# One fused transformer block on one core: a new order of work at the start, between the two attentions and in the last batch

## The chip, the cores and the metric

The kernel runs on 1 core of one Trainium2 chip. The core's engines work from their own instruction queues and wait for each other through semaphores: TensorE (PE in the profile, with PEld for its weight loads), VectorE (DVE), ScalarE (ACT), GpSimd (POOL) and SyncE (SP), which only issues DMAs here. The metric is the device time of one execution in microseconds; of the kernel before it is 650.85 us, the median of three runs from 650.26 to 653.42 us.

## The reference

Eight batches of 56 tokens with 128 features (`x`) attend twice to eight contexts of 1500 rows (`ctx`). Cut to what matters:

```python
x = x + tanh(g_xattn[0]) * attention0(layernorm(x), ctx)    # 16 heads of 8, softmax over 1500 keys, biases, Wo
x = x + tanh(g_ffn[0]) * ffn0(layernorm(x))                  # weights rounded to -1, 0, 1; relu; 128 -> 512 -> 128
x = x + tanh(g_xattn[1]) * attention1(ctx, layernorm(x))     # 8 heads of 64
x = x + tanh(g_ffn[1]) * linear8(layernorm(x))               # rows and weights rounded to 8 bits, then scaled back
# attention1: xn = layernorm(ctx)*gamma+beta; ln = layernorm(latents)*gamma_l+beta_l; q = ln@Wq
#   keys = [rotary(xn@Wk), ln@Wk], values = [xn@Wv, ln@Wv]: 1500 + 56 of them; softmax; @Wo
# linear8: s = max|row|/127; round(row/s) clipped to -128..127; (rows @ w.T) * s * w_scale + bias
```

All of it is in fp32 here, or in pairs of fp16 numbers (a high part and the rest) that stand for fp32.

## The kernel before

The program is written by hand for each engine; no scheduler moves anything. The order on an engine is the order of its code, and tables of short names at the top of the file (`START`, `PRE`, `EARLY`, `LATE`, `ACT_EARLY`, ...) give the order of the pieces within a batch. Five stages follow each other.

**Start.** The 448 tokens are normalised and turned, and batch 0's context is turned (jobs T0 to T2, PE transposes), multiplied to keys (K0 to K2) and values (V0 to V2); the queries of all batches are made. Then come 24 pieces of scores (`max_piece`, 112 x 500 each, line 1067), of which VectorE takes the maximum of each row (line 441), since the softmax subtracts a maximum that is fed back as rows (`max_rows`, N0 to N3, with a diagonal built by GpSimd). The T and K jobs of batch 1 stand ahead of these pieces and between them. After the last of the rows the first scores of the attention proper (line 1089) can start.

**Attention 0.** For each of eight batches, 12 chunks of 125 keys: scores (1089), exponential on ScalarE (1462), sums of the probabilities with values and ones (1105), some chunks added up by GpSimd first (870); between the chunks the next batches' jobs and pieces. In the last batch (`batch_a(..., left=0)`) ScalarE normalises one chunk of batch 0's context after each exponential for the second attention (`xhat_c`, line 1443), PE forms two small products at chunk 4 (`gsum` and `kb`, lines 1177 and 1182) from sums and splits that VectorE prepares (lines 566 to 572), and VectorE rounds the weights of the two small networks (`round_clip`; `sc3` for the last one).

**Between the attentions.** `normalise_a` of the last batch (lines 514 to 525), the output projection of all batches (1231), a residual and a normalisation of the tokens (`norm_tokens`), the ternary network (1249, 1255), another residual and two normalisations at once, the queries of attention 1 (1267). Beside it the first context's keys are drawn: a 128 x 500 product in a ring of two banks (`prep_c`, K00 to K32, line 1145), rotated by VectorE (`rotate_c`, 597, two instructions each), the halves swapped by four DMAs of SP (`swap_halves`, 782) and added by GpSimd (`add_c`, 916). The scores of attention 1 (`scores_c`, 1297) wait for two of these sums each.

**Attention 1.** For each batch four score blocks (S0 to S3), exponentials (1518), transposes of the probabilities (T.., line 1318, all through the one bank `misc`), 13 sums (P0 to P12, line 1332) for each half of the heads, a scaling (R, 1342) and, on VectorE, `finish_c` (615), which GpSimd merges into `pxa` (928). EARLY of a batch holds the sums of the batch before, LATE its own first half. Beside it the next batch's keys are drawn.

**Tail.** After the last merge the values' projection of all eight batches (1390, into four banks, copied by VectorE at 688), the output projection (1398), the residual (690), the normalisation, the rounding (693 to 701), a transpose (1024), the 8-bit product (1405), four vector instructions over all tokens (706 to 709) and one store (814).

PE takes its instructions in order, so one that waits holds back all that stand behind it; the same holds for each other engine and for SP's DMAs.

## Time and profile before

| | |
|---|---|
| median of three runs | 650.85 us (650.26 to 653.42) |
| the profiled execution's own time | 654.19 us |
| its span, first to last instruction | 652.4 us |
| mean granted TensorE clock | 0.938 |
| PE busy / share of the span | 566.0 us / 87% |
| DVE | 465.4 us / 71% |
| ACT | 334.8 us / 51% |
| POOL | 367.9 us / 56% |
| HBM read, written | 16.42 MB, 0.23 MB |

The profiled execution lies 3.3 us above the median, and 1.8 us of it are outside the span. The busy times are means over five stages with different limits: where PE is busy nine tenths of the time it paces the work, and where it is not, the chain of waits has to be followed instruction by instruction. The granted clock is 1.00 at 2.4 GHz and 0.50 at 1.2 GHz.

### The profile page before, as it was taken

Reading aid. Unit: us, or ns where it says so; the run is one execution under the profiler, and the core shown is the slowest. Engines: PE = TensorE matmul, PEld = TensorE weight load, DVE = VectorE, ACT = ScalarE, POOL = GpSimd, SP = SyncE. Lnnn points to the kernel's source line nnn. Section 1 sums busy time; section 2 is a strip of 40 time slices with the busy share of each in tenths; the row PEclk is TensorE's granted clock in tenths of the full one; section 3 lists DMA queues with packets and bytes.
Section 4 is the critical chain, followed back from the end, with each engine's and each line's share of the span. In section 5 each row is a group of like instructions: output and inputs, shape, how many; then the busy total and the mean of one; then the engine's idle time right before and its main releaser. Section 6 shows DMA issues by size and latency. Waiting matters only on the chain.

```text
span 652.4 us, 11097 instructions
## 1 busy us (share of the span) xinstructions
PE 566.0 (87%) x4197; PEld 355.6 (55%) x4197; DVE 465.4 (71%) x909; ACT 334.8 (51%) x655; POOL 367.9 (56%) x280
## 2 busy tenths in 40 slices
PE   4879999999999999778588989989898998989881
PEld 3426464655555454444245756667575765766651
DVE  4683889898889799785688768768586667763125
ACT  2514565555655555555156765655565665535400
POOL 5024655657566667651468767583957658494200
PEclk9957999999999999797799999989899998989986
DMA  3542513130404040112364544425343533332000
GB/s 115 128 114 50 145 61 74 47 86 34 107 14 120 11 108 1 48 31 76 84 154 97 143 96 111 120 56 142 94 102 89 143 95 70 77 91 48 1 0 14
DMA packets 20359, 52.16 MB, mean 80 GB/s; under 512 B 6152, under 2 KB 10057, under 8 KB 20243
## 3 DMA queue, kind: packets, MB, share of 16 engines
q1 hardware_dynamic: 19872, 51.33, 30.5%
q8 instruction: 33, 0.54, 0.4%
q10 hardware_dynamic: 434, 0.13, 0.1%
q14 instruction: 20, 0.16, 0.1%
HBM read 16.42 MB, written 0.23 MB: 26 GB/s over the span
## 4 chain that ended last, share of the span: by engine, by line
PE 58%; DVE 11%; issue 10%; POOL 7%; DMA 6%; SPq 4%; ACT 3%; POOLq 0%; DVEq 0%; ACTq 0%
PE banks L1332 10%; PE banks L1145 7%; PE banks L1105 6%; PE banks L1067 6%; PE banks L1318 6%; DMA ctx_nat<-in_ctx 5%; PE banks L1297 5%; POOL arena L916 4%; PE banks L1051 4%; SPq L722 4%; PE banks L1089 4%; DVE arena L597 3%; DVE arena L441 3%; PE banks L1048 3%; PE banks L1342 2%
## 5 line engine op out<-in xcount | busy, mean ns | idle before, releaser
L597 DVE SCALAR_TENSOR_TENSOR arena<-banks,arena 128x500 f32<-128x500 f32 x192 | 129.7, 732 | 46.5 <-POOL arena L916 22.4
L441 DVE TENSOR_REDUCE arena<-banks 112x1 f32<-112x500 f32 x192 | 123.9, 674 | 37.4 <-PE banks L1067 36.5
L916 POOL TENSOR_TENSOR arena<-arena 128x1500 f32<-128x1500 f32 x32 | 99.3, 3102 | 39.8 <-DMA arena<-arena 38.4
L870 POOL TENSOR_TENSOR arena<-arena 125x896 f32<-125x896 f32 x48 | 100.2, 2088 | 36.3 <-ACT arena L1462 34.9
L1546 ACT ACTIVATE arena<-banks 125x448 f32<-125x448 f32 (+1 forms) x112 | 57.8, 516 | 97.2 <-PE banks L1318 95.5
L1332 PE MATMUL banks<-arena 125*128 125x224 f32 x384 | 95.7, 363 | 0.9 <-DVE arena L615 0.9
L1462 ACT ACTIVATE arena<-banks 125x896 f32<-125x896 f32 x96 | 87.7, 913 | 11.0 <-PE banks L1089 10.3
L606 DVE TENSOR_REDUCE arena<-banks 120x2 f32<-120x1500 f32 (+1 forms) x32 | 56.9, 1778 | 32.7 <-PE banks L1297 26.4
L1067 PE MATMUL banks<-arena 96*112 96x500 f16 x192 | 74.5, 422 | 2.0 <-DVE arena L441 1.5
L1145 PE MATMUL banks<-arena,wk_hi 128*128 128x500 f16 x192 | 59.2, 390 | 17.1 <-DVE arena L597 14.3
L1318 PEld LDWEIGHTS banks<-ident,arena 120*125 120x125 f32 (+1 forms) x416 | 59.2, 188 | 24.8 <-issue 9.3
L1318 PE MATMUL banks<-ident,arena 120*125 120x120 f32 (+1 forms) x416 | 69.2, 287 | 3.7 <-ACT arena L1546 3.7
L1332 PEld LDWEIGHTS banks<-arena 125*128 125x128 f32 x384 | 68.7, 196 | 6.4 <-ACT tmp L1550 1.2
L859 POOL TENSOR_TENSOR arena<-ident_h,arena 112x448 f16<-112x448 f16 x32 | 29.8, 932 | 56.6 <-DVE arena L454 56.6
L1105 PE MATMUL banks<-arena 125*32 125x224 f32 x768 | 58.2, 373 | 3.7 <-ACT arena L1462 3.7
L1518 ACT ACTIVATE arena<-banks,arena 120x750 f32<-120x750 f32 (+1 forms) x64 | 57.2, 901 | 0.0
L1089 PE MATMUL banks<-arena 128*125 128x224 f16 x384 | 55.1, 267 | 0.4 <-ACT arena L1430 0.4
L1089 PEld LDWEIGHTS banks<-arena 128*125 128x125 f16 x384 | 44.6, 140 | 14.1 <-issue 5.9
L1297 PE MATMUL banks<-arena 64*56 64x375 f32 (+2 forms) x512 | 47.6, 486 | 3.8 <-issue 1.8
L1067 PEld LDWEIGHTS banks<-arena 96*112 96x112 f16 x192 | 25.0, 133 | 42.6 <-DVE arena L441 22.9
L1443 ACT ACTIVATE ctx_nat<-ctx_nat,arena 125x128 f32<-125x128 f32 x96 | 41.3, 484 | 2.6 <-POOL arena L888 2.6
L904 POOL TENSOR_TENSOR arena<-ctx_nat,rows 125x1536 f32<-125x1536 f32 x8 | 27.5, 3442 | 25.7 <-PE banks L1332 25.7
(183 smaller groups left out, 808.7 us busy)
## 6 DMA issues: line engine op xcount, KB each, us to landing
arena<-arena SPq DMA_DIRECT2D x128, 187.5 KB, 3.4
arena<-arena SPq DMA_DIRECT2D x96, 93.8 KB, 2.2
ctx_nat<-in_ctx SPq DMA_DIRECT2D x8, 672.0 KB
ctx_nat<-in_ctx SPq DMA_DIRECT2D x5, 750.0 KB
arena<-in_ctx SPq DMA_DIRECT2D x2, 750.0 KB
ctx_nat<-in_ctx SPq DMA_DIRECT2D x3, 250.0 KB
arena<-arena SPq DMA_DIRECT2D x2, 375.0 KB, 9.5
arena<-in_cos SPq DMA_DIRECT2D x1, 750.0 KB, 4.6
```

The lines of the kernel that those rows point to most:

```text
L441: dve.tensor_reduce(max3[0:112, k // 3, k % 3:k % 3 + 1], bank[0:112, 0:NB], AX.X, ALU.max)\
L597: ins = dve.scalar_tensor_tensor(out=to, in0=bank, scalar=kb[:, a:a + 1], in1=table_j[:, cols_j], op0=ALU.add, op1=ALU.mult)
L870: pool.tensor_tensor(psum[0:KP], pt[0][0:KP] if k == 1 else psum[0:KP], pt[c % RING_P][0:KP], ALU.add).then_inc(pooled, 1)
L916: pool.tensor_tensor(kr[b.s][:, a, 0:S], kr[b.s][:, a, 0:S], us[a % 2], ALU.add)\
L1067: pe.matmul(banks_of[k % len(banks_of)][0:112, 0:NB], qb[b.s][0:96, g, m * 112:(m + 1) * 112], ks[b.s][0:96, g, j * NB:(j + 1) * NB], star ...
L1089: mm = pe.matmul(st_bank[c % 2][0:KP, g // 2, (g % 2) * GQ:(g % 2 + 1) * GQ], ks[b.s][:, g, c * KP:(c + 1) * KP], qb[b.s][:, g, :], start= ...
L1105: mm = pe.matmul(acc[32 * g:32 * g + 32, min(w, 1) * GQ:(min(w, 1) + 1) * GQ], ones[0:KP, 0:32] if w else val[b.s][0:KP, c, 32 * g:32 * g ...
L1145: mm = pe.matmul(bank[:, 0:NB], w[:, cols_a], v[:, j * NB:(j + 1) * NB], start=(n == 0), stop=(n == 2))
L1297: mm = pe.matmul(score4[64 * c:64 * c + Q, 2 * r + k, 0:keys], q1[rows, a, b.n * Q:(b.n + 1) * Q], kr[b.s][rows, a, start:start + keys], s ...
L1318: mm = pe.transpose(misc[0:n, k * ROWS:(k + 1) * ROWS], prob[u % 2][0:ROWS, r, at:at + n], ident[0:ROWS, 0:ROWS])
L1332: mm = pe.matmul(acc[:, half * QUAD:(half + 1) * QUAD], xn[b.s][0:KP, c, :] if c < NC else lat_nat[0:Q, b.n, :], prob_t[0:KP, h, c, :] if ...
L1462: act.activation(pt[c % RING_P][0:KP], st_bank[c % 2][0:KP, :, 0:448], ACT.Exp).then_inc(exp_done, 1)
```

## The change

**Start.** PE runs 40 transposes of the identity before its first job and 20 more before T2; their result is not used. Of batch 1's jobs only the order moves: T0 to T2 and K0 to K2 now stand between the pieces, and VectorE takes the low parts of the keys in other places among its maxima. PE from the third T job of batch 0 on; `ctx_nat0` and `ctx_nat1` are the contexts of batches 0 and 1, `w0` the weights, 112x500 a piece. Before:

```order
L1045 MATMUL banks<-ident,ctx_nat0 128x125 x8
L1204 MATMUL banks<-ones,arena 96x1 x4
L1051 MATMUL banks<-arena,w0 128x500 x3
L1199 MATMUL banks<-nrm_t,arena 96x448 x4
L1048 MATMUL banks<-w0,arena 125x128 x12
L1045 MATMUL banks<-ident,ctx_nat1 128x125 x12
L1051 MATMUL banks<-arena,w0 128x500
L1067 MATMUL banks<-arena 112x500 x6
L1051 MATMUL banks<-arena,w0 128x500
L1067 MATMUL banks<-arena 112x500 x6
```

The same place on PE in the changed kernel, from the second group of identity transposes on:

```order
L1261 MATMUL banks<-ident 128x128 x20
L1111 MATMUL banks<-ident,ctx_nat0 128x125 x4
L1274 MATMUL banks<-ones,arena 96x1 x4
L1117 MATMUL banks<-arena,w0 128x500 x3
L1269 MATMUL banks<-nrm_t,arena 96x448 x4
L1114 MATMUL banks<-w0,arena 125x128 x12
L1133 MATMUL banks<-arena 112x500 x4
L1111 MATMUL banks<-ident,ctx_nat1 128x125 x4
L1133 MATMUL banks<-arena 112x500 x2
L1111 MATMUL banks<-ident,ctx_nat1 128x125 x8
L1133 MATMUL banks<-arena 112x500 x2
L1117 MATMUL banks<-arena,w0 128x500
```

The four first pieces follow batch 0's values at once; batch 1's transposes and its first key product, which stood ahead of them, come after four, six and eight pieces.

**The last batch of attention 0.** `xhat_c` begins after the third exponential instead of the first, and the last two exponentials are followed by two chunks each (`XHAT_AT`). On VectorE the rounding of the last weights (`sc3` and what follows it) moves ahead of the wait for `kb`, and the third low part (`x_lo_c(..., 2)`) stands right behind `normalise_a` and no longer behind the first token normalisation.

**Between the attentions.** PE draws K00 ahead of the output projection, K11 after the ternary network, and runs 88 identity transposes in eight groups (`keep_busy`). GpSimd computes the first power before it multiplies the context by gamma, and that multiplication now waits for the normalised tokens. VectorE's rotations (two `SCALAR_TENSOR_TENSOR arena<-banks,arena` each) are spread over the chain of tokens. VectorE from the bias of the ternary network (`tok<-rows`) to the split of the latents (the CAST); `nrm` is the normalised tokens, `nrm_t` their transpose. Before:

```order
L408 SCALAR_TENSOR_TENSOR tok<-rows,tg,tok 112x512
L597 SCALAR_TENSOR_TENSOR arena<-banks,arena 128x500 x6
L413 SCALAR_TENSOR_TENSOR tok<-banks,tg,tok 112x512
L391 BN_STATS stats<-tok 112x6 x4
L394 BN_AGGR mv<-stats 112x2 x4
L398 TENSOR_SCALAR var<-mv 112x4
L402 TENSOR_SCALAR nrm<-tok,mv,rstd 112x128 x4
L597 SCALAR_TENSOR_TENSOR arena<-banks,arena 128x500 x2
L637 TENSOR_SCALAR nrm_t<-banks,cols 128x448
L639 CAST arena<-nrm_t 128x448
```

The same place on VectorE in the changed kernel:

```order
L428 SCALAR_TENSOR_TENSOR tok<-rows,tg,tok 112x512
L618 SCALAR_TENSOR_TENSOR arena<-banks,arena 128x500 x2
L433 SCALAR_TENSOR_TENSOR tok<-banks,tg,tok 112x512
L409 BN_STATS stats<-tok 112x6 x4
L412 BN_AGGR mv<-stats 112x2 x4
L416 TENSOR_SCALAR var<-mv 112x4
L618 SCALAR_TENSOR_TENSOR arena<-banks,arena 128x500 x2
L422 TENSOR_SCALAR nrm<-tok,mv,rstd 112x128 x4
L618 SCALAR_TENSOR_TENSOR arena<-banks,arena 128x500 x2
L700 TENSOR_SCALAR nrm_t<-banks,cols 128x448
L618 SCALAR_TENSOR_TENSOR arena<-banks,arena 128x500 x6
L705 CAST arena<-nrm_t 128x448
```

The rotation of the second key block's last third (K12), which stood ahead of `nrm_t`, is now the first of the three behind it; the first third moves into the wait for GpSimd's power, and two thirds of the third block move ahead of the CAST.

**The last batch of attention 1 and the tail.** The tokens of batches 0 to 5 (three of four tiles) are projected (V0 to V3 into the ring's banks, O), normalised, rounded, turned (Y), multiplied (L) and stored beside the last batch's work; for batches 6 and 7 the same chain (one tile) follows at the end, with a store of its own. The last batch has own tables (`END`, `ACT_END`): its fourth score block's transposes use four banks instead of `misc`, the sums of its second half go to `ring[1]` (Q0 to Q12), and VectorE instead of GpSimd joins its last half. The rounding keeps one clip where the product is turned (`clip_out`), and bias and scales are applied earlier. PE's last rows before:

```order
L1332 MATMUL banks<-arena 128x224 x3
L1342 MATMUL banks<-nrm_t,ones 128x448
L1332 MATMUL banks<-arena,raw 128x224
L1332 MATMUL banks<-arena 128x224 x12
L1332 MATMUL banks<-arena,raw 128x224
L1342 MATMUL banks<-arena,ones 128x448
L1390 MATMUL banks<-arena,w1v_sb 64x448 x8
L1398 MATMUL banks<-w1o_sb,arena 112x128 x16
L1024 MATMUL banks<-ident,nrm 128x112 x4
L1405 MATMUL banks<-w3t,nrm_t 112x128 x4
```

PE's last rows in the changed kernel (1494 is `sum_last`, 1486 the 8-bit product, 1470 and 1478 the two projections):

```order
L1494 MATMUL banks<-arena 128x224 x3
L1486 MATMUL banks<-w3t,arena 112x128 x3
L1494 MATMUL banks<-arena 128x224 x6
L1470 MATMUL banks<-arena,w1v_sb 64x112 x4
L1494 MATMUL banks<-arena 128x224
L1428 MATMUL banks<-arena,ones 128x448
L1494 MATMUL banks<-arena 128x224 x2
L1494 MATMUL banks<-arena,raw 128x224
L1470 MATMUL banks<-arena,w1v_sb 64x112 x4
L1478 MATMUL banks<-w1o_sb,arena 112x128 x4
L1090 MATMUL banks<-ident,nrm 128x112
L1486 MATMUL banks<-w3t,arena 112x128
```

After the last sum there remain half of the heads' projection for two batches, one tile's output projection, one transpose and one product. The diff, cut to its core:

```diff
+XHAT_AT = {2: [0], 3: [1], 4: [2], 5: [3], 6: [4], 7: [5], 8: [6], 9: [7], 10: [8, 9], 11: [10, 11]}
...
+END = [["S1", "V0", "V1", "T00", "P0", "P1", "T01", "P2", "P3", "T02", "V2", "V3", "S2", "P4", "P5", "T10", "P6",
...
+DONE = 3
...
+        hid_out = [kr0[:, :, 0:112 * DONE], kr0[:, :, 800:912]]
+        turned_out = [kr0[:, 0, 400:400 + 112 * DONE], kr0[:, 1, 400:512]]
+        step_out = [kr0[0:112, 2, 400:400 + D * DONE].rearrange("p (t d) -> p t d", t=DONE),
+                    kr0[0:112, 3, 400:400 + D].rearrange("p (t d) -> p t d", t=1)]
+        tiles_out = [range(DONE), range(DONE, T)]
...
-            def norm_tokens(k, src, name=None, twice=False):
-
-                for t in range(T):
+            def norm_tokens(k, src, name=None, twice=False, beside=None, tiles=range(T)):
...
+                if beside:
+                    beside()
                 dve.wait_ge(rstd_ready, k + 1)
...
-            maxima(batch_a_of(0), 0, 4)
+            maxima(batch_a_of(0), 0, 8)
             k_lo_a(batch_a_of(1), 0)
...
+            step(dve.tensor_reduce(sc3[:, 0:1], raw[:, 2, 0:D], AX.X, ALU.max, apply_absolute_value=True))
...
                 x_lo_c(Batch(0, 0), w)
-            step(dve.tensor_reduce(sc3[:, 0:1], raw[:, 2, 0:D], AX.X, ALU.max, apply_absolute_value=True))
...
             normalise_a(batch_a_of(B - 1))
+            x_lo_c(Batch(0, 0), 2)
...
+            def heads_out(a):
+                dve.wait_ge(pe_part, part[f"v{a}"])
+                tick(dve.tensor_copy(hid_out[0][:, a, :], ring[a % 2][:, 0:112 * DONE]), f"v{a}")
...
+                norm_tokens(3 + k, tok, tiles=tiles, beside=beside)
...
+                step(dve.tensor_scalar(nrm[:, cut, :], nrm[:, cut, :], ROUND, -128.0, ALU.subtract, ALU.max),
+                     f"nrm{3 + k}")
...
+            def clip_out(k, name, bank):
+                dve.wait_ge(pe_part, part[name])
+                step(dve.tensor_scalar(turned_out[k], bank[:, 0:112 * len(tiles_out[k])], 127.0, None, ALU.min),
+                     f"nrm_t{3 + k}")
...
+            def put_out(k, name, bank):
+                tiles = tiles_out[k]
+                cut = slice(tiles[0], tiles[-1] + 1)
+                dve.wait_ge(pe_part, part[name])
+                for i, t in enumerate(tiles):
+                    ins = dve.scalar_tensor_tensor(out=step_out[k][:, i, :], in0=bank[0:112, i * D:(i + 1) * D],
+                                                   scalar=amax[0:112, T + t:T + t + 1], in1=ws_row[0:112, :],
+                                                   op0=ALU.mult, op1=ALU.mult)
+                step(ins)
+                step(dve.tensor_tensor(tok[:, cut, :], tok[:, cut, :], step_out[k], ALU.add), f"out{k}")
...
             norm_tokens(1, tok, "nrm1")
-            x_lo_c(first, 2)
+            dve.wait_ge(rope_in, 2 * SEG)
+            rotate_c(first, 0, 0)
...
+            norm_tokens(2, tok, "nrm2", twice=True, beside=lambda: rotate_c(first, 1, 0))
...
+            max_c(b, 1)
+            for a in range(NP1):
+                heads_out(a)
+            max_c(b, 2)
+            max_c(b, 3)
+            finish_c(o, 1, turn_at(b, EARLY, "R"))
+            tokens_out(0, "proj1", ring[0])
+            clip_out(0, "tok3", ring[0])
             finish_c(b, 0, turn_at(b, LATE, "R"))
-            finish_c(b, 1, turn_at(b, LATE, "R") + 1)
...
+            put_out(0, "lin", ring[0])
+            dve.wait_ge(pe_part, part["w0"])
+            tick(dve.tensor_copy(hid_out[1][:, 0:2, :], ring[0][:, 0:224].rearrange("p (a q) -> p a q", a=2)), "w0")
+            finish_c(b, 1, turn_at(b, LATE, "R") + 1, ring[1])
...
-            step(dve.tensor_scalar(nrm[:], nrm[:], ROUND, None, ALU.subtract))
-            step(dve.tensor_scalar(nrm[:], nrm[:], -128.0, 127.0, ALU.max, ALU.min), "nrm3")
-            dve.wait_ge(pe_part, part["tok3"])
-            step(dve.tensor_copy(nrm_t[:], banks[:, 1, 0:448]), "nrm_t3")
-            dve.wait_ge(pe_part, part["lin"])
-            t3 = tmp[0:112, :].rearrange("p (t d) -> p t d", t=T)
-            step(dve.tensor_tensor(t3, banks[0:112, 2, :].rearrange("p (t d) -> p t d", t=T), scale, ALU.mult))
-            step(dve.tensor_tensor(t3, t3, on_tokens(ws_row[0:112, :]), ALU.mult))
-            step(dve.tensor_tensor(t3, t3, on_tokens(rows[0:112, 6, :]), ALU.add))
...
+            step(dve.tensor_tensor(pxa[:, 4:8].rearrange("p (c r) b q -> p r c b q", r=2)[:, :, :, B - 1, :],
+                                   one, two, ALU.add), "joined")
+            dve.wait_ge(pe_part, part["w1"])
+            tick(dve.tensor_copy(hid_out[1][:, 2:4, :], banks[:, 4, 0:224].rearrange("p (a q) -> p a q", a=2)), "w1")
+            tokens_out(1, "proj2", banks[:, 5, :])
+            clip_out(1, "tok4", banks[:, 6, :])
+            put_out(1, "lin2", banks[:, 7, :])
...
-            sp.wait_ge(vec, at_vec["out"])
-            sp.dma_start(out_tok, tok[:]).then_inc(out_in, SEG)
-            sp.wait_ge(out_in, SEG)
+            for k, tiles in enumerate(tiles_out):
+                sp.wait_ge(vec, at_vec[f"out{k}"])
+                cut = slice(tiles[0], tiles[-1] + 1)
+                sp.dma_start(out_tok[:, cut, :], tok[:, cut, :]).then_inc(out_in, SEG)
+            sp.wait_ge(out_in, 2 * SEG)
...
-            for h in range(2):
-                merge_c(Batch(B // 2 - 1, 1), h)
-
-            powers(3, T)
+            powers(3, DONE)
+            merge_c(Batch(B // 2 - 1, 1), 0)
+            powers(4, T, DONE)
...
-            for use, (n, what) in enumerate(START[:13]):
+            for use, (n, what) in enumerate(START[:9]):
+                if use in (0, 2):
+
+                    for _ in range((40, 0, 20)[use]):
+                        pe.transpose(start_bank[2][:, 0:D], ident[:], ident[:])
...
+                    for what in {3: ("T0",), 5: ("T1", "T2"), 7: ("K0",), 9: ("K1",), 13: ("K2",)}.get(k, ()):
+                        job(second, what, START.index((1, what)))
...
+            def keep_busy(bank, n):
+
+                for _ in range(n):
+                    pe.transpose(banks[:, bank, 0:D], ident[:], ident[:])
+
             prep_c(first, "X2")
+            prep_c(first, "K00")
+            keep_busy(5, 14)
...
+            keep_busy(7, 8)
...
-                elif f:
-                    prep_c(first, f"K1{f - 1}")
+                elif f == 1:
+                    prep_c(first, "K10")
+            prep_c(first, "K11")
+            keep_busy(5, 16)
             prep_c(first, "K12")
+            keep_busy(5, 8)
             transpose_tokens(banks[:, 5, :], 2).then_inc(pe_part, 1)
+            keep_busy(4, 8)
...
+                own = b.n == B - 1 and u == 3
+                if not (own or b.first and u + q == 0):
                     pe.wait_ge(t_free, use)
+                bank = banks[:, 4 + q, :] if own else misc
...
+            def sum_last(c):
+
+                if c in (0, 6, 8, 10, 12):
...
+                mm = pe.matmul(ring[1][:, (c >= NC // 2) * QUAD:((c >= NC // 2) + 1) * QUAD],
...
+                    elif what == "O":
+                        pe.wait_ge(vec, at_vec["v3"])
+                        project_out(ring[0], 0).then_inc(pe_part, 1)
+                    elif what == "Y":
+                        transpose_tokens(ring[0], 3, tiles_out[0]).then_inc(pe_part, 1)
+                    elif what == "L":
+                        linear(ring[0], 0)
...
+            pe.wait_ge(vec, at_vec["joined"])
+            project_heads(lambda a: banks[:, 4, (a - 2) * 112:(a - 1) * 112], range(4, 8), slice(2 * DONE, B))
+            pe.wait_ge(vec, at_vec["w0"])
+            project_out(banks[:, 5, :], 1, (0, 1))
+            pe.wait_ge(vec, at_vec["w1"])
+            project_out(banks[:, 5, :], 1, (2, 3)).then_inc(pe_part, 1)
+            transpose_tokens(banks[:, 6, :], 4, tiles_out[1]).then_inc(pe_part, 1)
+            linear(banks[:, 7, :], 1)
...
+                    for v in XHAT_AT.get(c, ()) if not left else ():
+                        xhat_c(Batch(0, 0), [v])
```

## Rows read from the trace of the kernel before

**Rows 1.** Stretches by engine: start:end, length, busy (instructions), clock, DMA share, GB/s.
```profile
50.20:264.00 213.80, 201.41 (x1852) 117.51 (x1852) 178.49 (x458) 120.80 (x178) 131.04 (x85) 0.99 0.24 65
264.00:344.90 80.90, 59.83 (x418) 33.89 (x417) 59.67 (x104) 37.54 (x71) 41.16 (x21) 0.85 0.29 80
589.10:624.50 35.40, 30.99 (x201) 22.51 (x200) 7.27 (x6) 14.24 (x35) 9.61 (x16) 1.00 0.09 23
624.50:652.40 27.90, 11.43 (x61) 7.36 (x60) 12.62 (x33) 0.54 (x1) 1.67 (x2) 0.71 0.03 8
```

**Rows 2.** Timeline of the start: start us, us, engine, line, operation, [idle before <-releaser].
```profile
7.63 1.07 PE L1045 MATMUL banks<-ident,ctx_nat 125*128 125x125 f32 x4 [7.63 <-DMA ctx_nat<-in_ctx]
...
14.09 4.98 PE L1051 MATMUL banks<-arena,w 128*128 128x500 f32 x6
18.90 3.17 PE L1199 MATMUL banks<-nrm_t,arena 128*96 128x448 f32 x8
...
21.91 2.78 PE L1048 MATMUL banks<-w,arena 128*125 128x128 f32 x24
...
28.18 2.44 DVE L441 TENSOR_REDUCE arena<-banks 112x1 f32<-112x500 f32 x4 [3.85 <-PE banks L1067]
...
35.99 2.04 PE L1051 MATMUL banks<-arena,w 128*128 128x500 f32 x2 [0.44 <-ACT arena L1430]
...
50.25 1.01 PE L1089 MATMUL banks<-arena 128*125 128x224 f16 x4 [0.44 <-ACT arena L1430]
```

**Rows 3.** Timeline of attention 0's last batch and of its end.
```profile
267.31 0.49 ACT L1443 ACTIVATE ctx_nat<-ctx_nat,arena 125x128 f32<-125x128 f32 x1 [2.64 <-POOL arena L888]
...
268.68 4.60 POOL L870 TENSOR_TENSOR arena<-arena 125x896 f32<-125x896 f32 x2 [1.47 <-ACT arena L1462]
...
271.57 1.73 DVE L572 TENSOR_TENSOR arena<-cols,arena 128x1 f16<-128x1 f32 x1
...
275.29 0.38 PE L1177 MATMUL banks<-amax,ones 128*128 128x2 f32 x2
...
285.97 0.54 ACT L1486 ACTIVATE arena<-banks 128x448 f32<-128x448 f32 x1 [0.62 <-PE banks L1105]
...
288.15 0.62 DVE L514 TENSOR_TENSOR arena<-arena,table 128x448 f32<-128x448 f32 x1
...
290.86 1.36 PE L1231 MATMUL banks<-w,arena 128*112 128x128 f32 x8 [4.38 <-DVE arena L525]
```

**Rows 4.** DMA issues from 290 to 300: KB each, us from issue to landing.
```profile
arena<-in_sin SPq DMA_DIRECT2D x1, 750.0 KB, 6.0
```

**Rows 5.** Timeline between the attentions.
```profile
299.59 0.62 DVE L623 COPY nrm_t<-banks 128x448 f32<-128x448 f32 x1 [1.76 <-PE banks L1024]
...
300.36 5.67 PE L1249 MATMUL banks<-nrm_t,w1t 128*128 128x448 f32 x8 [0.81 <-DVE nrm_t L623]
...
316.50 1.38 DVE L597 SCALAR_TENSOR_TENSOR arena<-banks,arena 128x500 f32<-128x500 f32 x2
...
323.35 3.36 POOL L916 TENSOR_TENSOR arena<-arena 128x1500 f32<-128x1500 f32 x1 [3.45 <-DMA arena<-arena]
```

**Rows 6.** Timeline of the last batch and the tail.
```profile
595.10 2.84 POOL L916 TENSOR_TENSOR arena<-arena 128x1500 f32<-128x1500 f32 x1 [4.44 <-DMA arena<-arena]
...
626.53 4.70 PE L1390 MATMUL banks<-arena,w1v_sb 128*64 128x448 f32 x16 [2.03 <-POOL arena L928]
...
631.16 3.75 PE L1398 MATMUL banks<-w1o_sb,arena 128*112 128x128 f32 x32
...
637.30 1.02 POOL L830 TENSOR_TENSOR rstd<-var,neg_half 128x4 f32<-128x4 f32 x1 [10.82 <-DVE var L398]
...
649.47 0.36 SPq L814 DMA_DIRECT2D out<-tok  x1
```

**Rows 7.** Timeline around a rise of the clock.
```profile
292.01 1.91 PE L1238 MATMUL banks<-ident,raw 128*128 128x128 f32 x8
```

**Rows 8.** PE alone around it: start:end, length, busy (instructions), clock, DMA share, GB/s.
```profile
294.00:296.00 2.00, 1.49 (x6) 0.74 0.97 405
```

227 lines of the change are left out of this document (137 added, 90 removed), and 4 rows, old and new, of the table END.

## The prediction

> **What bounds the kernel now.** I read the stretches by engine first, then the timelines of the three places that the change touches. In the long stretch of attention 0 PE is busy 201.41 of 213.80 us, so whatever moves its beginning moves its end as well; the same holds for the last batch of attention 1, 30.99 of 35.40 us. Between them, from 264.0 to 344.9, PE is busy 59.83 of 80.90 us at a mean clock of 0.85: there a chain of waits sets the time. The tail after the last sum, 624.5 to 652.4, is one chain with PE busy 11.43, VectorE 12.62 and GpSimd 1.67 of 27.90 us [rows 1]. At the start PE waits for the first context until 7.63, and its first key products run at half clock: six passes in 4.98 us, 0.83 each, where the queries that follow need 3.17 / 8 = 0.40 for 448 columns [rows 2]. The sum is made against the profiled execution, 654.19 us of its own (a span of 652.4 and 1.8 outside it). That lies 3.3 above the median of 650.85; I take the differences over to the median.
>
> **Start: a gain of 4.0.** First term, the clock. The 40 identity transposes need no context, so they fill the idle 7.63 us, and the 20 others stand ahead of T2, a job that waits for a transfer. If they raise the clock, the six key passes take 500/448 x 0.40 = 0.44 each, 2.65 instead of 4.98: 2.3 gained. Second term, the order. Batch 0's values end at 21.91 + 2.78 = 24.7, but VectorE's first maximum starts at 28.18 after 3.85 of waiting for PE [rows 2], because batch 1's three T jobs and a K stand in between. In the new order the pieces follow at once: the first maximum comes at 24.7 - 2.3 + 0.45 = 22.85, 5.3 earlier in all. From there 24 maxima of 2.44 / 4 = 0.61 pace the way to the first scores at 50.25. What was moved must now run between the pieces, and one key job at half clock took 2.04 there, with only two pieces of cover (1.2) ahead of VectorE running dry [rows 2]. Three such jobs give back 0 (full clock, hidden) to 3 x 0.84 = 2.5, and the transposes up to 0.5 more; I take 1.3, in the middle, since the clock there is uncertain. 5.3 - 1.3 = 4.0. Bounds: 5.3 with nothing given back; at the low end the clock gains nothing and all 3.0 of the moved work comes back, with 0.7 for transposes that overrun: -0.7.
>
> **Last batch of attention 0 and between the attentions: a gain of 1.5.** The first `xhat` makes ScalarE wait 2.64 for a GpSimd product, and the exponentials behind it wait too [rows 3]. Moving it behind the third exponential removes that, and with it the half clock that PE shows afterwards (about 1.7, an estimate from the mean clock of 0.85 [rows 1]): PE reaches `gsum`, which started at 275.29 without a wait, about 4.3 earlier, near 271.0. What is late next is VectorE's split for it: its last instruction, on a single column, took from 271.57 to 273.30, just as long as GpSimd's two sums beside it (268.68 to 273.28) held on [rows 3]. That instruction is not moved by the change, and the sums start about 1.5 earlier at best (their wait for the exponential was 1.47). So a new wait of 2.3 or more appears on PE at `gsum` and `kb`, behind which stand the last chunks' scores, so that ScalarE waits as well, and a half clock may follow. ScalarE also has one chunk more left (0.49). The last sums, copied at 285.97, come between 1.5 earlier and 2.5 later; I take 0.5 later, nearer to the row, as the stall returns what the removed wait gave. The normalisation began 1.6 after that copy ended, at 288.15 [rows 3], since `sc3` stood ahead of it; now it follows directly, and comes 1.0 earlier with all that waits for it, from the output projection at 290.86 on.
>
> Behind this projection I expect 0.5. VectorE's first rotation (K00) now stands ahead of the turned tokens' copy (299.59) and needs the rotary tables, whose transfer takes 6.0 us from its issue [rows 4]; PE's eight passes of the ternary network go from 5.67 to about 8 x 0.40 = 3.2 if the clock is up [rows 2, 5], 2.5 gained for the tokens. But the next attention waits for the key sums, not the tokens alone: the second block's rotation (316.50), a swap by DMA, which GpSimd's sum at 323.35 waited for, and that sum itself, 3.36 [rows 5]. The last third of this rotation now stands behind the latents' `nrm_t`, so most of the 2.5 is spent there. The 88 identity transposes hide in waits such as the 4.38 ahead of 290.86. Bounds for the whole: 4.5 (the sums 2.0 earlier yet, 1.0 more behind), -2 (the sums 2.5 later, nothing behind).
>
> **End: a gain of 7.9.** The tail had 27.9 from the last sum on. Of it 652.40 - 649.47 = 2.9 follow the issue of the store [rows 1, 6] and stay. Ahead of that, one tile of four remains: on PE a quarter of half the heads' projection (4.70 / 8 = 0.6 at most) with a quarter of the output projection (3.75 / 4 = 0.9 at most), a transpose and a product, together 1.3 to 2.0; GpSimd's power 1.02 [rows 6] and a merge; on VectorE 17 instructions instead of 33, most a quarter as wide. By the mean of the row, 12.62 / 33 = 0.38, those would be 6.5; by the fixed part of such small ones nearer 4.4. I take 1.3 + 1.0 + 4.4, and 0.9 for the copy on ScalarE and the hand-overs: 7.6, and the new tail is 10.5.
>
> Against these 17.4 stands the work that moves into the last batch, where PE has 4.4 us to spare in 35.4 [rows 1]. PE: the projection of 336 of 448 columns, 4.70 x 0.75 = 3.5 at the row's clock, 1.8 at full; the output projection 3.75 x 0.75 = 2.8; transposes and product about 1.9. I take 2.3 for the first, 7.0 together. Waits: S2 still can't start before GpSimd's fourth key sum ends at 595.10 + 2.84 = 597.94 [rows 6], so what is moved ahead of it is partly free; but the turned tokens wait for the rounding, this for the power, and the power now stands on GpSimd behind a weighting. PE takes its instructions in order, and so the sums behind wait too. I take 2.5. 27.9 - 10.5 - 9.5 = 7.9. Bounds: 10 (the waits fill PE's idle time), 4 (waits of 5 and the slower projection).
>
> The sum: 4.0 + 1.5 + 7.9 = 13.4. 654.2 - 13.4 = 640.8 for a profiled execution like this one, **637.5** against the median.
>
> **A rule against it.** By the trace PE can raise its clock with transposes alone: from 292.01 it does eight of 128 x 128 in 1.91, 0.24 each, at half clock [rows 7], and in the stretch 294 to 296 the granted clock is 0.74, a mean of both levels [rows 8]. The Trainium skill ("TensorE: Matmul & The Clock Gate", Part 4: PE-mode transpose) says that the full clock doesn't engage for transposes, since they don't count as busy PE in the same way. By it the 148 dummies would be a cost and no help, which is the last rival below.
>
> **Rivals.**
> - The end waits (0.17). The three-tile chain runs through PE, VectorE and GpSimd in turn, and each late link stops the sums of attention 1's last batch; a drop to half clock would double the passes behind it. For it: the tail's power waited 10.82 on its predecessors [rows 6], and GpSimd has other work in the new place. Against: tables set each link several sums apart. The end gains 1 to 4: 641.5 to 645, say 643.5.
> - The middle flows (0.13). GpSimd's sums release VectorE's split before PE comes to `gsum`, the clock stays up and nothing is given back at the start: 4.5 + 5.3 + 8.5 = 18.3, 632.5. Against it stands the single column of 1.73.
> - The dummies don't lift the clock (0.08). Then 40 at 0.24 [rows 7] take 9.6, which overruns the 7.63 by about 3.7 with the span's first instructions, and the 20 add 4.8 less the wait that they fill; the keys come some 7 later, 3.0 of which the new order returns: 4 lost. Between the attentions 88 x 0.24 = 21.1, as much as all of PE's idle time from 264.0 to 344.9 [rows 1]; where a group doesn't fit its gap it lies on the path, and I take a quarter, 5. It decides against the change from an end gain of 9 downwards: 650.85 + 9 - 7.9 = 652.0, and with the end at its lower bound 655.9; say 654. Against it is the rise in [rows 8].
>
> **How the numbers follow.** The forecast has 0.62, with a range of its own from 634 to 641.5. About 0.5% (3.25 us) is what a measurement of this kernel tells from no change. The first two rivals and the forecast are faster by more, 0.92 together, of which 0.01 goes to a worse end; the last one is split by the bound at 654.1, 0.03 above it and the rest within. So faster 0.91, same 0.06, slower 0.03. The range that leaves out no more than 2 in 10 goes from 630, beyond the second rival, to 646, beyond the first.
>
> **What would show it.** At the start: key passes of 0.44, the first maximum near 23 and the first scores near 46. In the last batch of attention 0: a wait of PE at `gsum` or `kb` for VectorE, and the normalisation right behind the sums' copy. Between the attentions: the chain still through the second block's swap and sum on GpSimd. At the end: about 10.5 from the last sum to the end of the span, and in the batch a wait of PE for the rounded tokens. The forecast is wrong if the clock after the dummies stays at 0.50, if S2 of the last batch is held for more than the fourth key sum, or if the last sum comes later than about 624.5 - 5.5 + 9.5 = 628.5.

## The result

The changed kernel takes 636.81 us (median of four, 633.11 to 638.33), the kernel before 652.13 in the same series (650.26 to 654.47): a ratio of 0.9749, with an interval from 0.9705 to 0.9794. The forecast was 637.5. The two profiled spans differ by more, 652.4 - 631.3 = 21.1 us, since the profiled execution of the changed kernel is the fastest of its four and that of the kernel before lies above its median.

The stretches of the changed kernel by engine, cut at the events of the table below, but for the second row, which begins 1.6 us after the last batch's first scores (start:end, length, then busy time and instructions of PE, PEld, DVE, ACT, POOL, the granted clock, DMA share and GB/s):

```profile
0.00:43.52 43.52, 33.03 (x173) 22.09 (x173) 32.03 (x90) 14.68 (x25) 13.44 (x22) 0.93 0.49 132
255.40:280.06 24.66, 20.23 (x228) 11.63 (x228) 22.55 (x35) 16.49 (x27) 15.42 (x8) 0.93 0.12 33
280.06:313.25 33.19, 26.05 (x171) 19.66 (x171) 23.22 (x49) 10.73 (x24) 12.62 (x8) 1.00 0.32 93
577.14:620.15 43.01, 37.23 (x258) 27.57 (x257) 16.83 (x36) 15.02 (x36) 10.50 (x17) 1.00 0.10 23
620.15:631.30 11.15, 3.08 (x20) 2.00 (x19) 5.12 (x17) 0.00 (x0) 0.56 (x1) 0.69 0.02 5
```

Against [rows 1], the tail's 27.90 us with 11.43 of PE have become 11.15 with 3.08, and the last batch holds 37.23 us of PE instead of 30.99; the tail of [rows 1] begins behind the last scaling, 1.0 us later than that of the table. Between the attentions the clock is 1.00 throughout.

The table gives each stage of each profiled kernel, read from PE's timeline: to the first scores of attention 0 (start), to the first scores of its last batch (attention 0), to the output projection (last batch 0), to the first scores of attention 1 (between), to the second score block of its last batch (attention 1), to the end of the last sum of probabilities with values (last batch 1), to the end of the span (tail). The names below the second row are those of the experiments.

| kernel | start | attention 0 | last batch 0 | between | attention 1 | last batch 1 | tail | span |
|---|---|---|---|---|---|---|---|---|
| before | 50.25 | 212.87 | 27.74 | 35.95 | 262.31 | 34.43 | 28.85 | 652.4 |
| changed | 43.52 | 210.24 | 26.30 | 33.19 | 263.89 | 43.01 | 11.15 | 631.3 |
| s_only | 43.14 | 209.85 | 27.97 | 36.47 | 262.06 | 34.01 | 29.10 | 642.6 |
| a_only | 50.32 | 210.74 | 26.26 | 35.23 | 261.60 | 34.57 | 28.68 | 647.4 |
| m_only | 49.36 | 210.74 | 26.65 | 34.83 | 262.92 | 34.01 | 28.99 | 647.5 |
| e_only | 50.13 | 210.46 | 27.96 | 36.45 | 262.38 | 46.38 | 11.14 | 644.9 |
| no_start_dummies | 46.06 | 212.35 | 27.20 | 34.23 | 262.98 | 42.68 | 11.10 | 636.6 |
| no_between_dummies | 43.64 | 210.74 | 27.16 | 36.28 | 264.48 | 42.71 | 11.19 | 636.2 |
| kb_later | 46.13 | 209.97 | 25.13 | 33.17 | 264.80 | 43.25 | 11.15 | 633.6 |
| power_first | 46.09 | 211.44 | 27.22 | 33.24 | 264.14 | 41.42 | 11.65 | 635.2 |
| split_early | 45.77 | 218.53 | 23.16 | 33.39 | 264.01 | 43.08 | 11.16 | 639.1 |
| rot_early | 46.45 | 210.89 | 27.24 | 31.16 | 262.96 | 42.74 | 11.16 | 632.6 |
| combo | 45.65 | 218.71 | 23.21 | 31.15 | 262.68 | 41.40 | 11.10 | 633.9 |
| final | 43.97 | 210.92 | 26.27 | 31.19 | 264.75 | 40.93 | 11.17 | 629.2 |

The 21.1 us of the two profiles are: start 6.7, attention 0 2.6, its last batch 1.4, between 2.8, attention 1 -1.6, last batch and tail together 9.1. The 2.6 of attention 0 are no effect of the change: kernels in which that stage and all ahead of it are as before (a_only, e_only) have 210.74 and 210.46 there, and the kernel before happened to be profiled with 212.87.

The start of the changed kernel, on PE and, in the second fence, on VectorE (start, us, engine, line, operation, then what it waited for):

```profile
1.73 6.96 PE L1261 MATMUL banks<-ident 128*128 128x128 f32 x40 [1.73 <-POOL neg_half L890]
8.53 0.59 PE L1111 MATMUL banks<-ident,ctx_nat 125*128 125x125 f32 x4
...
13.43 2.75 PE L1117 MATMUL banks<-arena,w 128*128 128x500 f32 x6
...
28.69 1.10 PE L1117 MATMUL banks<-arena,w 128*128 128x500 f32 x2 [1.23 <-DVE arena L455]
```

```profile
22.62 3.60 DVE L461 TENSOR_REDUCE arena<-banks 112x1 f32<-112x500 f32 x6 [1.17 <-PE banks L1133]
```

The six key passes take 2.75 us instead of 4.98, the first maximum comes at 22.62 instead of 28.18 [rows 2], and a key product of the second batch takes 1.10, where the last of the three took 2.04 [rows 2]. Until 8.53 PE ran nothing but transposes of the identity, and the four transposes of the first job then take 0.59 where they took 1.07 [rows 2]. The granted clock is 1.00 in the records of the key passes of both kernels (14.09 to 19.10 before, 13.43 to 16.20 now), so at this place the half clock is read from the times alone.

The last batch of attention 0 in the changed kernel, engine by engine:

```profile
257.84 6.79 POOL L936 TENSOR_TENSOR arena<-arena 125x896 f32<-125x896 f32 x3
...
257.98 0.49 ACT L1583 ACTIVATE ctx_nat<-ctx_nat,arena 125x128 f32<-125x128 f32 x1 [0.54 <-POOL arena L954]
...
261.53 0.38 PE L1243 MATMUL banks<-amax,ones 128*128 128x2 f32 x2
...
262.93 1.72 DVE L592 TENSOR_TENSOR arena<-cols,arena 128x1 f16<-128x1 f32 x1
...
264.71 0.20 PE L1248 MATMUL banks<-arena,wk_hi 128*128 128x1 f16 x2 [2.79 <-DVE arena L592]
...
276.65 0.74 DVE L580 SCALAR_TENSOR_TENSOR arena<-banks,cols,arena 128x500 f16<-128x500 f32 x1 [1.10 <-ACT arena L1593]
277.31 0.62 DVE L534 TENSOR_TENSOR arena<-arena,table 128x448 f32<-128x448 f32 x1
```

ScalarE's wait of 2.64 us [rows 3] is 0.54, and in its place PE waits 2.79 us at `kb` for VectorE's one-column instruction, which ends (264.65) as GpSimd's three sums end (264.63). That is the new wait of the forecast, in its place and size. PE reached `gsum` 7.8 us after the batch's first scores at 253.76 instead of 12.2 (275.29 after 263.12), 4.4 earlier; the projection came only 1.4 earlier. From 257.84 on VectorE waits only once in this batch, 1.10 us for ScalarE shortly ahead of `normalise_a` (line 534).

### The profile page after: what moved, and what is told of

Same layout as the page of the kernel before. It is cut to its first block, busy times and chain, and to the rows that moved or that the text cites. A ratio compares the mean times of both kernels' runs of the same rounds, so it can differ in the third digit from the quotient of the medians.

```text
span 631.3 us, 11446 instructions
## 1 busy us (share of the span) xinstructions
PE 565.3 (90%) x4361; PEld 365.7 (58%) x4361; DVE 471.6 (75%) x923; ACT 335.6 (53%) x655; POOL 368.7 (58%) x280
## 4 chain that ended last, share of the span: by engine, by line
PE 64%; DVE 13%; issue 8%; POOL 7%; ACT 3%; DMA 2%; SPq 2%; POOLq 0%; DVEq 0%; ACTq 0%
PE banks L1418 10%; PE banks L1211 7%; PE banks L1171 7%; PE banks L1133 7%; PE banks L1404 6%; PE banks L1381 5%; POOL arena L982 4%; PE banks L1155 4%; PE banks L1114 4%; DVE arena L618 4%; PE banks L1117 3%; DVE arena L461 3%; PE banks L1428 2%; PE banks L1111 2%; PE banks L1202 2%
## 5 line engine op out<-in xcount | busy, mean ns | idle before, releaser
L1418 PE MATMUL banks<-arena 125*128 125x224 f32 x360 | 91.4, 366 | 0.0
L1133 PE MATMUL banks<-arena 96*112 96x500 f16 x192 | 71.3, 401 | 1.7 <-DVE arena L461 0.8
L1418 PEld LDWEIGHTS banks<-arena 125*128 125x128 f32 x360 | 64.8, 199 | 5.8 <-issue 0.6
L1155 PEld LDWEIGHTS banks<-arena 128*125 128x125 f16 x384 | 44.2, 139 | 13.4 <-issue 5.2
L1133 PEld LDWEIGHTS banks<-arena 96*112 96x112 f16 x192 | 23.8, 128 | 38.5 <-DVE arena L461 21.1
L970 POOL TENSOR_TENSOR arena<-ctx_nat,rows 125x1536 f32<-125x1536 f32 x8 | 27.6, 3447 | 26.9 <-PE banks L1418 25.6
```

What stands on the lines that cost most here:

```text
L1133: pe.matmul(banks_of[k % len(banks_of)][0:112, 0:NB], qb[b.s][0:96, g, m * 112:(m + 1) * 112], ks[b.s][0:96, g, j * NB:(j + 1) * NB], star ...
L1155: mm = pe.matmul(st_bank[c % 2][0:KP, g // 2, (g % 2) * GQ:(g % 2 + 1) * GQ], ks[b.s][:, g, c * KP:(c + 1) * KP], qb[b.s][:, g, :], start= ...
L1418: mm = pe.matmul(acc[:, half * QUAD:(half + 1) * QUAD], xn[b.s][0:KP, c, :] if c < NC else lat_nat[0:Q, b.n, :], prob_t[0:KP, h, c, :] if ...
```

## The experiments

Each kernel's edit is shown by its core lines; the ratio is against the kernel before, run beside it.

**The four parts, each alone on the kernel before.** s_only has the start, a_only the last batch of attention 0, m_only the part between the attentions, e_only the last batch and the tail:

```diff
s_only:
-            maxima(batch_a_of(0), 0, 4)
+            maxima(batch_a_of(0), 0, 8)
...
+                        pe.transpose(start_bank[2][:, 0:D], ident[:], ident[:])
...
+                    for what in {3: ("T0",), 5: ("T1", "T2"), 7: ("K0",), 9: ("K1",), 13: ("K2",)}.get(k, ()):
a_only:
-                        xhat_c(Batch(0, 0), [c])
+                    for v in XHAT_AT.get(c, ()) if not left else ():
m_only:
+            prep_c(first, "K00")
+            keep_busy(5, 14)
e_only:
-            half_c(b, EARLY, left=False)
-            half_c(b, LATE, left=False)
+            for half, slots in enumerate(END):
```

> The kernel before with the start's part alone (identity transposes, new order of the second batch's jobs and of VectorE's maxima). Theory 1, the parts add up and each acts in its own stage: first scores of attention 0 near 43.5 us instead of 50.25, all later stages as long as before, so 6.5 to 7 us less in the time (ratio near 0.990). Theory 2, the shorter attention 0 of the changed kernel (211.9 against 214.5 us) also comes from the start's part: then 9 us less (0.986), and attention 0 is 2.6 us shorter in this trace too. If attention 0 is as long as before here, or differs between kernels in which neither it nor the start is changed, its 2.6 us are spread and no effect.

Measured: 0.9885 (0.986 to 0.991), first scores at 43.14. The start alone is worth 7 us, and attention 0 (209.85) is as long as in kernels without it. Theory 1 holds.

> The kernel before with the last batch of attention 0 alone changed (xhat from the third exponential on, the last weights' scale ahead of kb). Theory 1: the 2.64 us wait of ScalarE goes, but PE gets a wait of 2 to 3 us at kb for VectorE's one-column instruction, which ends with GpSimd's sums; last scores to output projection 1 to 2 us shorter (26.2 us before), time 1 to 2 us less (ratio 0.997 to 0.999). Rival: the stall takes all back and the projection starts no earlier, ratio 1.000.

Measured: 0.997 (0.9946 to 0.9995), last batch 26.26 instead of 27.74, with a wait of 2.8 us at `kb`. Theory 1 holds, at 1.5 us.

> The kernel before with the part between the attentions alone (K00 ahead of the projection, 88 identity transposes, rotations spread, power ahead of gamma). Theory 1: output projection to the first scores of attention 1 takes 33.2 instead of 35.9 us, of which some 1 to 1.6 is given back in attention 1 because its later key sums don't come earlier; time 1 to 3 us less (0.995 to 0.998). Rival: attention 1 absorbs all of it, ratio 1.000.

Measured: 0.9979 (0.9959 to 0.9998). The ratio lies in theory 1's range, but the stage is 34.83, not the 33.2 that it gave, only 1.1 us shorter than before: here `sc3` still stands ahead of the normalisation, PE waits 2.21 us ahead of the projection, and in its first 8 us the stretch has a granted clock of 0.79, where the changed kernel has 1.00. So this part seems to need the other one ahead of it; no run has these two alone.

> The kernel before with the last batch and the tail alone changed. Theory 1: the last batch from its second score block to the last sum takes 43.0 instead of 35.4 us, the tail from there 11.2 instead of 27.9, so 9 us less (ratio near 0.986). Rival: part of that comes from the earlier parts having moved the batch against the transfers; then the batch is longer here and the gain 5 to 7 us (0.989 to 0.992).

Measured: 0.9883 (0.9846 to 0.992), 5.8 us in the profile (57.5 against 63.3 for batch and tail) and a batch of 46.38. PE of e_only from 615 on (stretch, length, PE's busy time and instructions, clock, DMA share, GB/s):

```profile
615.00:625.00 10.00, 7.09 (x30) 0.79 0.00 0
625.00:634.00 9.00, 8.76 (x42) 0.86 0.08 19
```

PE waits at the same places in both kernels; behind the wait of 2.38 us for the rounded tokens the clock is at half for a time here, and in the changed kernel it is 1.00. The size is the rival's, its reason hardly: the wait for GpSimd's key sum, which hangs on the transfers, is 1.49 us instead of 1.05, 0.4 of the 3.4 by which the batch is longer. The rest comes with the lower clock. Six other kernels have the same wait, 2.38 or 2.39 us, and their batches take 42.68 to 43.25; what lets the clock fall in this trace alone is not shown.

The four ratios lie 0.0115, 0.0030, 0.0021 and 0.0117 below 1, together 0.0283, against 0.0251 (0.0206 to 0.0295) for the whole change: within what these times tell the parts add up.

**Do the identity transposes lift the clock?**

```diff
no_start_dummies:
-                    for _ in range((40, 0, 20)[use]):
+                    for _ in range(0):
no_between_dummies:
-                for _ in range(n):
+                for _ in range(0):
```

> The changed kernel without the 60 identity transposes at its start. Theory 1, they raise the clock for the key products: the six key passes take 4.5 to 5 us again instead of 2.75, the second batch's jobs between the pieces may run at half clock too, first scores at 45.5 to 47 us instead of 43.5, time 2 to 3.5 us more than the changed kernel (ratio to the kernel before near 0.979). Theory 2, transposes don't lift the clock and the start's gain is the order's alone: first scores at 43.5 or, by their 9.3 us of PE, earlier; ratio 0.975 or lower.

> The changed kernel without the 88 identity transposes between the attentions. Theory 1, they hold the clock: without them the ternary network's eight passes take 4.5 to 5.7 us again instead of 3.27 and the stretch from the output projection to attention 1's first scores 34.5 to 36 us instead of 33.2 (ratio near 0.978). Rival: the chain of rotations, swap and sum sets the end of this stretch whatever the clock, 33.2 within 0.5, ratio 0.975.

Measured: 0.9772 (0.9742 to 0.9802) and 0.9781 (0.9752 to 0.9811), both inside the interval of the changed kernel, so the times alone can't tell; the stages do. The key products of no_start_dummies:

```profile
14.05 5.24 PE L1117 MATMUL banks<-arena,w 128*128 128x500 f32 x6
```

The ternary network in the changed kernel, and in no_between_dummies:

```profile
288.05 3.27 PE L1328 MATMUL banks<-nrm_t,w1t 128*128 128x448 f32 x8 [0.63 <-DVE nrm_t L689]
```

```profile
290.38 5.53 PE L1328 MATMUL banks<-nrm_t,w1t 128*128 128x448 f32 x8 [1.03 <-DVE nrm_t L689]
```

Without them the key products cost 2.5 us more (5.24 for 2.75) and the stretch between the attentions 36.28 instead of 33.19, with the ternary network back at 5.53, at a granted clock of 0.58 instead of 1.00. So these fp32 transposes do lift and hold the clock here. The Trainium skill ("TensorE: Matmul & The Clock Gate", Part 4: PE-mode transpose) says that they don't; these rows say otherwise, and the measurement decides.

What the start keeps of it is less clear. Without the transposes K1 and K2 of the second batch run at full clock (1.10 us each), and the first scores come at 46.06. Five of the eight traces that have the transposes and no more come at 45.65 to 46.45, with K1 or K2 at half clock, so there the 2.5 us are gone again; three come at 43.14 to 43.64.

**What the wait at kb hangs on.**

```diff
 kb_later:
+            step(dve.tensor_tensor(b_split[:, 1:2], cols[:, 8:9], b_split[:, 0:1], ALU.subtract), "b_split")
             step(dve.tensor_reduce(amax[:, 0:2], raw[:, 0:2, :], AX.X, ALU.add, ...), "abs_sum")
-                    if not left and c == 4:
+                    if not left and c == 5:
 split_early:
                 normalise_a(batch_a_of(n))
+                if n == 3:
+                    dve.wait_ge(wb_in, 6 * SEG)
+                    step(dve.tensor_reduce(amax[:, 0:2], raw[:, 0:2, :], AX.X, ALU.add, ...), "abs_sum")
...
```

> The changed kernel with gsum and kb one chunk later on PE (behind the sixth chunk) and VectorE's two one-column instructions ahead of the sums and splits that GpSimd's adds slow down. Theory 1, the 2.79 us wait at kb is a new cost of the change, followed by about 1 us of half clock: no wait above 0.5 us at gsum or kb, the last batch of attention 0 (scores of the last three chunk groups to the output projection) 22.5 to 23.5 us instead of 26.3, ratio near 0.970. Rival: VectorE's rounding (10.7 us behind kb) or ScalarE sets the end anyway, 25 us or more, ratio 0.973 to 0.975.

> The changed kernel with the weights' sums and splits and the two one-column instructions (all that gsum and kb wait for) done by VectorE three batches earlier; gsum and kb stay behind the fifth chunk. Theory 1, that stage still loses its wait of 1.5 to 2.8 us for VectorE beside GpSimd's sums and the half clock behind it: no wait at kb, the last batch of attention 0 at 22.5 to 24 us (26.3 in the changed kernel, 27.2 in its sisters), the batch that does the splits at most 1 us longer; ratio 0.970 to 0.972. Rival: the rounding beside GpSimd's sums or ScalarE sets the end, 25 to 26 us; ratio 0.975.

Measured: kb_later 0.9734 (0.97 to 0.9768), last batch 25.13, with 1.51 us of the wait left. Theory 1 missed the wait (none above 0.5) and the batch (22.5 to 23.5), and the rival's 25 us came out. The one-column instruction, although it now comes first, takes as long as before beside GpSimd's sums:

```profile
260.18 0.16 DVE L586 CAST arena<-cols 128x1 f16<-128x1 f32 x1
260.37 1.91 DVE L587 TENSOR_TENSOR arena<-cols,arena 128x1 f16<-128x1 f32 x1
```

And VectorE now sets the end, as the rival says: from this instruction to the end of the normalisation at 281.17 it never waits. The batch is 1.2 us shorter than in the changed kernel, about the 1.10 us for which VectorE waited there.

split_early 0.9828 (0.9803 to 0.9853): the last batch falls to 23.16, without a wait at `kb`, as theory 1 says. But five instructions of VectorE, 6.7 us in the changed kernel, have left this batch with the wait. The one-column instruction, which now runs when GpSimd's two additions are over, takes 0.16:

```profile
174.68 4.29 POOL L938 TENSOR_TENSOR arena<-arena 125x896 f32<-125x896 f32 x2
...
179.74 0.16 DVE L582 TENSOR_TENSOR b_split<-cols,b_split 128x1 f16<-128x1 f32 x1
```

Attention 0 grows to 218.53, since the splits came where the next batch's maxima were due. PE's waits there (us, times, longest), behind which the granted clock is 0.50 from 180 to 184:

```profile
PE banks L1135 <- DVE arena L462: 5.4, 1, 5.4
```

So taking 1.3 of the 2.79 us off the wait at `kb` gives 1.2 us, or 2.1 against the four kernels with this batch at 27.2, and then VectorE's own work sets the end; the 3 to 4 us of split_early come with that work gone as well. VectorE has no hole for it in the place that I chose; the expected "at most 1 us" for that batch was wrong by 7.

**The wait for the rounded tokens.**

```diff
 power_first:
                     merge_c(o, 1)
+                if not left:
+                    powers(3, DONE)
                 weigh_c(b, 1)
...
-            powers(3, DONE)
```

> The changed kernel with GpSimd's power for the three tiles ahead of the last weighting instead of behind it. Theory 1, the 2.39 us wait of PE for the rounded tokens hangs on that place: the wait falls under 0.3 us, second score block to last sum 40.3 to 41 us instead of 43.0, and no half clock follows; ratio 0.970 or lower. Rival: the weighting, now 0.9 us or more later, is waited for by the scaling of the last half and takes it back: 42 us or more, ratio 0.974 to 0.975.

Measured: 0.9744 (0.9715 to 0.9772), batch 41.42. GpSimd's power and PE's transposes of the rounded tokens in the changed kernel, then in power_first:

```profile
604.68 0.85 POOL L895 TENSOR_TENSOR rstd<-var,neg_half 128x3 f32<-128x3 f32 x1
...
608.66 0.51 PE L1090 MATMUL banks<-ident,nrm 112*128 112x112 f32 x3 [2.39 <-DVE nrm L659]
```

```profile
607.69 0.86 POOL L895 TENSOR_TENSOR rstd<-var,neg_half 128x3 f32<-128x3 f32 x1 [3.98 <-DVE var L416]
...
612.06 0.51 PE L1091 MATMUL banks<-ident,nrm 112*128 112x112 f32 x3 [0.68 <-DVE nrm L659]
```

The wait falls by 1.7 us to 0.68, and the batch by 1.6, less than theory 1 gave (a wait under 0.3, a batch of 40.3 to 41), and the ratio can't be told from the changed kernel's. The place of the power is the cause of the 1.7; what is left is VectorE's own chain.

**The chain to attention 1.**

```diff
 rot_early:
+            rotate_c(first, 1, 0)
             dve.wait_ge(pe_part, part["ffn0"])
...
-            norm_tokens(2, tok, "nrm2", twice=True, beside=lambda: rotate_c(first, 1, 0))
-            rotate_c(first, 1, 1)
+            norm_tokens(2, tok, "nrm2", twice=True, beside=lambda: rotate_c(first, 1, 1))
+            rotate_c(first, 1, 2)
...
-            rotate_c(first, 1, 2)
```

> The changed kernel with VectorE's rotations of the second key block each one place earlier (K10 ahead of the residual that waits for the ternary network, K11 in the wait for GpSimd's power, K12 ahead of the latents' nrm_t). Theory 1, the chain rotation, swap, sum on GpSimd sets attention 1's first scores: the last rotation ends 2 us earlier and the stretch from the output projection to the first scores is 31 to 31.7 us instead of 33.2; attention 1 gives back up to 1 us, since the next key sums wait behind the queries. Rival: the tokens' chain (now with a rotation ahead of nrm_t) sets it, 33 us or more.

Measured: 0.9711 (0.9679 to 0.9743), 31.16 us between the attentions, and attention 1 not longer (262.96). The last rotation, GpSimd's sum and the first scores in the changed kernel:

```profile
302.94 1.38 DVE L618 SCALAR_TENSOR_TENSOR arena<-banks,arena 128x500 f32<-128x500 f32 x2
...
309.80 3.34 POOL L982 TENSOR_TENSOR arena<-arena 128x1500 f32<-128x1500 f32 x1 [5.50 <-DMA arena<-arena]
...
313.25 2.23 PE L1381 MATMUL banks<-arena 64*56 64x375 f32 x16 [3.56 <-issue]
```

and in rot_early:

```profile
305.43 1.38 DVE L618 SCALAR_TENSOR_TENSOR arena<-banks,arena 128x500 f32<-128x500 f32 x2
...
312.26 3.37 POOL L982 TENSOR_TENSOR arena<-arena 128x1500 f32<-128x1500 f32 x1 [3.42 <-DMA arena<-arena]
...
315.74 1.49 PE L1381 MATMUL banks<-arena 64*56 64x375 f32 x16 [1.50 <-issue]
```

Counted from the output projection (280.06 and 284.58), the rotation starts at 22.9 and 20.9, the scores at 33.2 and 31.2: the same 2.0. The chain from rotation over swap and sum sets this end, as theory 1 says. The stage shows this; the two kernels' intervals overlap.

**Together.**

> The changed kernel with the early splits, the early rotations and the power ahead of the last weighting. If the stages are independent the differences add: last batch of attention 0 about 3 us shorter, between the attentions 1.5 to 2, last batch of attention 1 about 1.6 plus the half clock that could follow its wait; about 6 us less than the changed kernel, ratio 0.964 to 0.967. If attention 1 absorbs what comes ahead of it (its key sums set its pace), 0.968 to 0.971.

Measured: 0.9749 (0.972 to 0.9778); the stages are those of the parts (23.21, 31.15, 41.40), but the early splits give 8 us back in attention 0 (218.71), and the ratio lies outside both expected ranges. The last kernel takes `kb_later` in their place and adds transposes in the start's waits:

```diff
 final:  kb_later, rot_early, power_first, and
+                        keep_start(8 if what == "K1" else 0)
                         job(second, what, START.index((1, what)))
+                    keep_start(8 if g < 3 else 0)
                     max_rows(first, g - 1, START.index((0, f"N{g - 1}")))
```

> The changed kernel with gsum and kb one chunk later, the rotations of the second key block one place earlier, the power ahead of the last weighting, and 24 more identity transposes at the start, eight ahead of the second batch's K1 and ahead of the first two row products. If the stages are independent: last batch of attention 0 about 24.6 us, between the attentions 31.2, last batch of attention 1 41.4, together 6 us less than the changed kernel with these stages at 27.2, 33.2 and 43.0; ratio 0.965 to 0.968. Theory on the start: the second batch's K1 ran at half clock (2.0 instead of 1.1 us) in those traces in which the first scores came at 46 us instead of 43.5, because PE waits 1.3 us for VectorE ahead of it; with the wait filled the first scores come at 43 to 44 us. Rival: the clock falls there all the same, 45.5 to 46.5 us.

Measured: 629.25 us, 0.9637 (0.9608 to 0.9666): faster than both kernels, the whole interval below that of the changed one. Between 31.19 and last batch 1 40.93 are as expected, first scores at 43.97 too. The last batch of attention 0 is 26.27, where 24.6 was expected and kb_later has 25.13: the same 1.51 us of wait is followed by a longer stretch at half clock (a granted clock of 0.56 from 265.5 to 270 and 0.71 to 275, where kb_later has 0.61 from 267.3 to 271 and 0.93 to 275).

The start's spread is read from the second batch's K1 and K2 in each trace. K1 in power_first and in final:

```profile
28.64 2.02 PE L1118 MATMUL banks<-arena,w 128*128 128x500 f32 x2 [1.26 <-DVE arena L455]
```

```profile
26.90 1.04 PE L1261 MATMUL banks<-ident 128*128 128x128 f32 x8
...
29.15 1.11 PE L1118 MATMUL banks<-arena,w 128*128 128x500 f32 x2 [1.21 <-DVE arena L455]
```

Of the eight traces with the start's transposes and this order but without the added ones, K1 or K2 ran at half clock in five, with first scores at 45.65 to 46.45, and not in three, with 43.14 to 43.64. In final neither did. One trace doesn't show that the added transposes are why. They also didn't fill the wait that the expectation names: behind the eight of them PE still waits 1.21 us ahead of K1, as long as without them. Only the waits ahead of the first two row products shrank, from 1.30 and 1.46 us in the changed kernel to 0.42 and 0.58.

## Why the prediction was right, and where it missed

- **The total.** Forecast 637.5, measured 636.81: 15.3 us gained for 13.4 forecast. The sum is close while its parts are not all. In part this is luck: the start has two values, and the slower one, in five traces of eight, lies near the forecast's 4.0; the profiled execution has the faster one.
- **Start, forecast 4.0 with an upper bound of 5.3.** The clock term and the order term are right: key passes 2.75 us (forecast 2.65), first maximum at 22.62 (22.85), and at 25.17 without the transposes. The reading behind the clock term was weaker than stated: between the eight transposes of [rows 7] and the rise at 295.0 PE also did products (one of 0.92 us at 294.35), so that trace didn't show that transposes alone raise the clock; the changed kernel's start does. The step that failed is "give back 1.3", with nothing as its best case. It is one of two values: in the five traces with half clock the first scores lie 3.8 to 4.6 ahead of the kernel before, in the three without 6.6 to 7.1. The bound missed that the kernel before itself had lost clock in that stretch, in the very row quoted for it (2.04 in [rows 2]); so the way from the first maximum to the first scores could become shorter than before, 20.9 us instead of 22.1.
- **Last batch of attention 0, forecast 1.0.** Measured 1.4, in a_only 1.5, in four later traces with this batch unchanged 0.5 to 0.6. Both steps are there: PE 4.4 earlier at `gsum` (forecast 4.3), and a new wait of 2.79 at `kb` (2.3 or more). What the forecast didn't have is that VectorE's own work fills this batch but for 1.1 us, so that a shorter wait gains little more (kb_later).
- **Between the attentions, forecast 0.5.** This missed: 2.8 in the profile. "Most of the 2.5 is spent" on the rotation behind the latents' `nrm_t` was wrong; that rotation started 22.9 us after the projection instead of 25.6, since everything ahead of it ran at full clock. The reading that the chain of rotation, swap and sum ends the stretch was right (rot_early). More than half is given back, so that 1.2 are left: attention 1 takes 1.6 us more than before, and 262.7 to 264.8 in all the traces with this part against 261.6 to 262.4 without.
- **End, forecast 7.9.** Measured 9.1. The new tail is 11.15 (10.5): VectorE's 17 instructions took 5.12 us, where the forecast put 4.4, a figure that none of its rows gave. The work moved into the batch is 6.2 us of PE (7.0). PE's idle time in the batch grew by only 1.4 (43.01 - 37.23 against 35.40 - 30.99) where 2.5 was taken for the waits; the wait for the rounded tokens is 2.39, and other waits became shorter. The mechanism of the first rival, a wait with half clock behind it, is what e_only shows; its gain of 5.8 in the profile lies between that rival's 1 to 4 and the forecast.
- **The dummies.** The last rival is refuted by the stages of the two kernels without them: 5.24 for 2.75 us of key passes, 36.28 for 33.19 between the attentions.

## What to carry to other kernels

When a wait on the path is taken away, look at what the engine meets next and when that was ready: here 4.4 us of lead at one product turned into 1.4, and a few small moves of what PE then waited for (a power, a rotation, two splits), with 24 more transposes, gave another percent. Before a wait is shortened, see whether another engine has any idle time left behind it: at `kb` VectorE had 1.1 us. Work that only holds the clock can pay in its stage where it fits into a wait that is there anyway (2.5 and 3.1 us in single traces, which the times of the kernels without it can't confirm). And take a term that depends on the clock as two values, not as their mean, and look in the old trace for the same loss before taking its pace as a floor.

## What the runs showed of the hardware

- A VectorE instruction of two operands on a single column of 128 took 1.72 to 1.91 us beside GpSimd's additions, and in two traces ended with them (273.30 and 273.28, 264.65 and 264.63); the cast of the same size ahead of it took 0.16. In split_early, with GpSimd idle, it took 0.16 as well. The Trainium skill ("GPSIMD Engine Reference", 2. Architecture) says that GpSimd's memory port is shared with VectorE, with which the trace agrees.
- The stage of attention 0 takes 209.85 to 212.87 us from trace to trace in the twelve kernels that leave it as it was. A single profile's stage is no better than that.
